# Every on-chip buffer of an attention and mixture-of-experts kernel placed at a multiple of 256 bytes

**Trace summary.** One profiled execution on the slowest core, in us unless ns is written; L12 is line 12 of the kernel. 1 busy time (PEld: TensorE's weight loads), 2 busy tenths in 40 slices (PEclk: granted clock), 3 DMA queues, 4 the chain that ended last, 5 costly groups with the idle time before them and its releaser, 6 DMA issues.

```text
span 605.7 us, 14079 instructions
## 1 busy us (share of the span) xinstructions
PE 565.1 (93%) x4557; PEld 521.0 (86%) x4557; DVE 488.8 (81%) x1062; ACT 379.3 (63%) x1143; POOL 157.3 (26%) x186
## 2 busy tenths in 40 slices
PE   5979899899998979899999999999999999999994
PEld 4667677677776759899999999999999999999993
DVE  3777767677687687967989989998998998899588
ACT  2578786777787862225667757766776776776230
POOL 2211000000010012002335435444543544442100
PEclk9989999999999998899999999999999999999998
DMA  8561000061001011061577666767757767761462
GB/s 229 177 184 79 19 1 19 5 196 59 0 18 35 3 36 37 18 244 71 169 249 240 196 217 232 228 195 231 244 182 226 242 209 212 220 218 36 132 207 95
DMA packets 68262, 84.95 MB, mean 140 GB/s; under 512 B 10181, under 2 KB 59205, under 8 KB 68101
## 3 DMA queue, kind: packets, MB, share of 16 engines
q1 hardware_dynamic: 63813, 74.30, 37.6%
q0 software_dynamic: 4416, 10.24, 5.8%
HBM read 73.19 MB, written 13.16 MB: 143 GB/s over the span
## 4 chain that ended last, share of the span: by engine, by line
PE 60%; issue 29%; DVE 8%; POOL 1%; DMA 1%; ACT 0%; SPq 0%; POOLq 0%; ACTq 0%; DVEq 0%
PE scores L837 19%; PE products_pv L851 14%; PE turned L851 14%; PE turned L837 6%; PE turned L823 2%; DVE X L1526 1%; DMA w<-in_L_xattn_Wv_dram 1%; DVE ht_lo L1326 1%; DVE pj_lo L1305 1%; POOL kb L567 1%; PE turned L680 1%; PE misc L897 1%; PE misc L648 0%; PE scores L634 0%; DVE negmax L1135 0%
## 5 line engine op out<-in xcount | busy, mean ns | idle before, releaser
L945 ACT ACTIVATE prob<-scores,negmax 128x154 f32<-128x154 f32 x256 | 97.1, 396 | 41.5 <-DVE negmax L1135 41.2
L1038 ACT ACTIVATE h_f<-scores,b_now 128x256 f32<-128x256 f32 x186 | 78.2, 472 | 60.4 <-PE scores L837 40.7
L837 PE MATMUL scores<-rows_turned_hi,fc_hi 128*128 128x256 f32 x372 | 104.0, 279 | 0.0
L837 PE MATMUL scores<-rows_turned_hi,fc_lo 128*128 128x256 f32 x372 | 103.6, 279 | 0.0
L837 PE MATMUL scores<-rows_turned_lo,fc_hi 128*128 128x256 f32 x372 | 103.6, 278 | 0.0
L975 ACT ACTIVATE pj_hi<-raw_pj 128x512 fp32r<-128x512 f32 x100 | 60.2, 628 | 68.9 <-PE turned L851 68.9
L1326 DVE TENSOR_TENSOR ht_lo<-h_f,ht_hi 128x512 fp32r<-128x512 f32 x124 | 85.7, 691 | 3.4
L1135 DVE TENSOR_REDUCE negmax<-scores 128x3 f32<-128x462 f32 (+1 forms) x96 | 55.2, 580 | 31.7 <-PE scores L700 30.8
L851 PE MATMUL products_pv<-pj_hi,ht_hi 128*128 128x256 f32 x248 | 74.5, 300 | 2.6 <-DVE ht_lo L1326 2.5
L592 POOL DMA_INDIRECT rows<-x_rows,src_row x46 | 48.3, 1050 | 89.2 <-issue 47.7
L851 PE MATMUL products_pv<-pj_hi,ht_lo 128*128 128x256 f32 x248 | 71.4, 288 | 0.0
(11 more groups left out here) (189 smaller groups left out, 1494.9 us busy)
## 6 DMA issues: line engine op xcount, KB each, us to landing
raw_pj<-in_L_ffn_Wproj_dram SPq DMA_DIRECT2D x46, 512.0 KB, 4.7
raw_fc<-in_L_ffn_Wfc_dram SPq DMA_DIRECT2D x23, 1024.0 KB, 5.0
v_blocks<-zeros SPq DMA_DIRECT2D x4, 640.0 KB, 7.5
vs<-v_blocks SPq DMA_DIRECT2D x4, 640.0 KB, 4.6
z_of_choice<-z_rows SPq DMA_DIRECT2D x4, 640.0 KB, 8.3
X<-in_x_dram SPq DMA_DIRECT2D x8, 256.0 KB, 5.1
x_rows<-y SPq DMA_DIRECT2D x8, 256.0 KB, 2.2
raw_fc<-in_L_ffn_Wfc_s_dram SPq DMA_DIRECT2D x2, 1024.0 KB, 5.9
```

The costliest lines, as they stand in the source:

```text
L837: last = mm(h_bank[p][:, c * BN:(c + 1) * BN], w[:, k, hid], xx[:, k, :], start=k == 0 and i == 0, stop=k == KC - 1 and i == 2)
L945: last = A(prob[:, n, h * KV:(h + 1) * KV], s_bank[u % S_BANKS][:, (h - h0) * KV:(h - h0 + 1) * KV], ACT.Exp, bias=negmax[:, par, j, hf, h ...
L1038: last = A(h_f[:, p, c, :], h_bank[p][:, c * BN:(c + 1) * BN], ACT.Gelu_apprx_tanh, bias=b1_now[:, par, 2 * p + c:2 * p + c + 1])
```

**Old kernel.**

| what | value |
| --- | --- |
| measured time, median of 3 | 605.37 us |
| time of the profiled execution | 607.49 us |
| its span in the trace | 605.7 us |
| TensorE matmuls, busy | 565.1 us (93%), 4557 |
| TensorE weight loads, busy | 521.0 us (86%), 4557 |
| VectorE busy | 488.8 us (81%), 1062 |
| ScalarE busy | 379.3 us (63%), 1143 |
| GpSimd busy | 157.3 us (26%), 186 |
| mean granted clock of TensorE | 0.985 of full speed |
| moved by DMA | 84.95 MB in 68262 packets, mean 140 GB/s |

**Task.**

```python
# h = layernorm(x)
qp, kp, vp = h @ Wq.T + bq, ctx @ Wk.T + bk, ctx @ Wv.T + bv     # split into 16 heads
scores = einsum('bhqd,bhkd->bhqk', qp, kp) / sqrt(256)
scores = where(mask == 1, -inf, scores)
x = x + tanh(g_xattn) * (softmax(scores) @ vp)
# h = layernorm(x), flattened to [2048, 256]
shared = new_gelu(h @ Wfc_s + bfc_s) @ Wproj_s + bproj_s
topk_p, topk_i = top_k(softmax(h @ Wr), 2)                        # gates, made to sum to 1
routed = sum over e of gate[:, e] * (new_gelu(h @ Wfc[e] + bfc[e]) @ Wproj[e] + bproj[e])
x = x + tanh(g_ffn) * (shared + routed)
```

**Change tried.** The three helpers that allocate SBUF buffers, and the two direct allocations, now ask for an alignment of 256 bytes; without the argument it was 32. No shape, no instruction and no semaphore is changed. The buffers' start addresses in each partition are, and the gaps between small buffers grow.

```diff
+ALIGN = 256
...
-        def sb(name, shape, dt=FP32):
-            return ctx.enter_context(nc.sbuf_tensor(name, shape, dt))
+        def sb(name, shape, dt=FP32, align=ALIGN):
+            return ctx.enter_context(nc.sbuf_tensor(name, shape, dt, align_bytes=align))
...
         def att_sb(name, shape, dt=FP32):
-            return attention.enter_context(nc.sbuf_tensor(name, shape, dt))
+            return attention.enter_context(nc.sbuf_tensor(name, shape, dt, align_bytes=ALIGN))
...
         def tmp(name, shape, dt=FP32):
-            return early.enter_context(nc.sbuf_tensor(name, shape, dt))
+            return early.enter_context(nc.sbuf_tensor(name, shape, dt, align_bytes=ALIGN))
...
-        row_hot = table.enter_context(nc.sbuf_tensor("row_hot", [P, TOPK, TILES, P], FP32R))
-        col_hot = table.enter_context(nc.sbuf_tensor("col_hot", [P, TOPK, TILES, QS], FP32R))
+        row_hot = table.enter_context(nc.sbuf_tensor("row_hot", [P, TOPK, TILES, P], FP32R, align_bytes=ALIGN))
+        col_hot = table.enter_context(nc.sbuf_tensor("col_hot", [P, TOPK, TILES, QS], FP32R, align_bytes=ALIGN))
```

**Estimate beforehand.** TensorE was taken to bound the kernel through its expert blocks. From 605.4 us, 0 to 1 us was taken off for VectorE accesses and first transfers, giving 605.2 us, with 602.5 to 608 us in 8 cases of 10.

**Outcome.** Slower: a run takes 1.2% more time than it did.

The changed kernel takes 612.85 us, the median of 4 runs (612.55 to 613.63), against 605.59 us before (4 runs, 604.83 to 607.15). The ratio is 1.012, with a 95% interval of 1.0105 to 1.0136: 1.2% slower, outside the range that was forecast.

A forecast was written before the change was run, and what follows sets the result against it.

The forecast's parts named there:

- The bound: Expert blocks, 360 to 420 us: TensorE is busy all 60 us with 516 instructions; VectorE has 5.7 us to spare.
- the one on the matmul's spare time: Experts' matmuls on TensorE: at most 9 ns of 116 ns, 8%, is not columns, and no row ties it to an address.
- The step on VectorE: SBUF subtraction on VectorE: at most 7 ns of 691 ns left for alignment, 0.9 us over 124 instructions, most behind TensorE.
- The step on the first transfers: Transfers in the first 30 us: if better aligned writes were 3% quicker, 0.6 us would be gained.
- The rival named for slower: Attention: VectorE's and ScalarE's accesses collide more, 2% on 240 us, 5 us, giving 610 us; slower by over 0.5%: chance 0.11.

**Why the prediction was wrong.**

The forecast was no change, 605.2 us within 602.5 to 608 us, with a chance of 0.11 for slower by over 0.5%. Measured were 612.85 us, 1.2% more.

**The main cause.** TensorE loads the next matmul's weights from SBUF while it reads the present one's moving operand: in the trace of the changed kernel such a load starts 10 ns after a matmul and lasts 0.19 us, until after the next matmul's start 0.12 us later. How fast the stream runs depends on where the two operands lie relative to each other modulo 256 bytes. Before, weights minus moving operand was 64 in the first layer of the experts, by the chance of odd sizes, and also in the second layer of every other routed block; aligning all buffers to 256 makes it 0 everywhere. The mean distance of the first layer's matmuls rose from 113.8 and 117.7 ns, in alternate blocks, to 120 ns, and that of the second layer from 118 to 120 ns in every other block. Each layer has 48 matmuls in a block. For two blocks that is 48 x 6.2 + 48 x 2.3 ns in the first layers and about 0.1 us in the second: 0.5 us, which is what the trace shows (23.39 to 23.90 us). Over 26 blocks it is 6.6 us of the 7.3 us between the medians.

That the relative place is the cause is shown by moving buffers alone. The kernel before, run again beside these, took 606.73 us. With the turned rows (the first layer's moving operand) and a small bias buffer shifted by 192 bytes in the aligned kernel, it took 605.47 us, 0.9979 of before; with the turned rows shifted by 64 bytes in the old kernel, onto the weights' remainder, 610.93 us, 1.0063; with every buffer at 96 past a multiple of 256, so aligned to 32 only but with equal remainders, 614.72 us, 1.0125; with the second layer's weights (the hidden values) and two small tables shifted by 64 bytes in the aligned kernel, 608.33 us, 1.0017. How the two reads hinder each other inside SBUF or TensorE is not shown.

**The bound was right.** It was said that TensorE bounds the experts' stream, at 60 of 60 us, and that VectorE has room. That held: 505 matmuls in place of 516 fill the same 60 us.

**The step that failed** was the one on the matmul's spare time: of 116 ns at most 9 ns, 8%, is not columns, "and nothing in the rows ties those to an address". Those 9 ns were what the old kernel already spent beyond its columns. They bound what a better layout could gain, not what a worse one can add, and the term was put at nothing because the rows named no address. After the change 60 us hold 505 matmuls, 119 ns each: 2.5 ns more, and 13 ns beyond the columns in the parts at 120 ns. The three starts it was read from are 10 ns apart in resolution and in one block, and the mean of 516 hides two levels. The chain of waits of the kernel before has the sign: the same 36 matmuls on the same buffers take 4.10 us in one block and 4.24 us in the next. A stream that waits for nobody and has two speeds is not at a fixed cost. 256 columns at 2.4 GHz are 106.7 ns; the fastest and the slowest part that any trace shows, 113.3 ns and 120 ns, are 16 and 32 cycles more. An estimate from these: between the two lie 6.7 ns x 96 x 31 = 20 us for the 31 blocks of 96 matmuls, and this change took a third of that.

The Trainium skill, "TensorE: Matmul & The Clock Gate", section "Back-to-back issue gap", says that in a stream the spacing of matmuls is set by the weight load and the matmul together. The trace agrees: the spacing moved with the relation of the two, from 116 to 119 ns on average, with the columns and the clock unchanged.

**The step on VectorE held, and was the wrong place to look.** From reduces that read PSUM it was worked out that at most 7 ns of a 691 ns subtraction could come from alignment. That set two different operations side by side, but the outcome bears it out: after the change the subtraction takes 691 ns still.

**The step on the first transfers can't be told from the scatter.** Up to 1 us was put on them. In the profiled executions a certain block of the experts starts at 280.95 us before and at 279.19 us after. But in the aligned kernel with only the turned rows shifted it starts at 281.07 us, and with only the hidden values (the second layer's weights) shifted at 280.94 us, so the gain is not tied to alignment.

**The rival named for slower** had ScalarE's and VectorE's accesses collide more in the attention, for 610 us. The time came out near it, but not in that way: those engines' durations are unchanged (396 ns for an exponential of ScalarE, 633 ns for a maximum of VectorE, in both), and the attention lost nothing: the experts' first matmul starts at 217.6 us before and at 215.2 us after. The loss lies in the experts' blocks, within TensorE. Moving the operand that TensorE streams there, and the small buffer behind it, gave it all back.

**What to carry to other kernels.**

Where TensorE runs without waits, read the distance from one matmul to the next in nanoseconds for each part of the stream, and compare it with columns over clock; if the same matmuls run at two speeds, look at the addresses of the weights and of the moving operand. Give the pair a chosen offset rather than one alignment for all buffers: here weights 64 bytes past the moving operand, modulo 256, were the best of four distances in the first layer and equal remainders the worst, 113.9 against 120.0 ns. A layout that is only moved or rounded can cost a per cent, as here, without a single changed instruction, so before two versions with different allocations are compared, that offset should be held the same.

**What the runs showed of the hardware that was not expected.**

- The distance of matmuls with 256 moving columns of float32r has levels at the full granted clock: 113.3, 117.8 and 120.0 ns, and 118.7 ns with 128 bytes between the operands modulo 256. These are means or medians over a part of a block, and from block to block between 310 and 550 us the mean of a first layer's 36 matmuls repeats to some 0.2 ns. Single distances spread more: 119 to 121 ns in the first layer of the changed kernel, 115 to 122 ns with 128 bytes between the operands.
- The level also depends on what ran ahead. With the addresses of its operands unchanged, the second layer of every other block went from 118 ns to 113 ns once the first layer ahead of it ran at 120 ns (the old kernel with the turned rows shifted by 64 bytes). In the kernel before, within the routed experts, the first layer is at 118 ns behind a second layer at 118 ns or less, and at 113 ns behind one at 120 ns. It is not the whole account: with the second layer's weights shifted by 64 bytes in the aligned kernel, all second layers stand behind a first layer at 120 ns and have 64 bytes between their operands modulo 256, yet those of the routed blocks run in turn at 113 and 118 ns. Their distances are 64 and 320 bytes modulo 512, which no run separates from other differences of the two slots. What in TensorE or SBUF keeps a level from one part to the next stays open; so does why 64 bytes is better than 192.
- The Trainium skill, "SBUF — State Buffer", section "Who interferes with whom", holds that TensorE's port for the moving operand and that for the weights are independent, and that only the port pair of VectorE and GpSimd causes contention. Here the two reads are not without effect on each other: in the first layer 6 ns of each matmul hang on their relative address, and for the kernel 0.998 against 1.012 of the time before. The measurement decides.
